# Attention with routed experts on one core: earlier stores and loads of the first unit, other work moved behind it

**Trace summary.** One profiled execution on the slowest core, in us unless ns is written; L12 is line 12 of the kernel. 1 busy time (PEld: TensorE's weight loads), 2 busy tenths in 40 slices (PEclk: granted clock), 3 DMA queues, 4 the chain that ended last, 5 costly groups with the idle time before them and its releaser, 6 DMA issues.

```text
span 616.2 us, 11885 instructions
## 1 busy us (share of the span) xinstructions
PE 510.0 (83%) x3769; PEld 215.6 (35%) x3770; DVE 446.8 (73%) x1068; ACT 410.2 (67%) x918; POOL 263.5 (43%) x534
## 2 busy tenths in 40 slices
PE   3547999889989998999899899989998834999960
PEld 1301223223222322233232223322322324999950
DVE  7689988687878787778878887888882153777650
ACT  2305888578767776787787777777777612788850
POOL 6400503235462455436355523614323142277764
PEclk9957999899999999999999999999999965999985
DMA  6445219721341152115213411531100003122200
GB/s 158 119 143 175 79 45 271 220 78 36 103 138 36 37 189 73 49 36 187 57 37 107 135 36 35 190 87 38 40 15 3 1 24 80 42 67 55 68 30 15
DMA packets 48657, 51.35 MB, mean 83 GB/s; under 512 B 8174, under 2 KB 36305, under 8 KB 48604
## 3 DMA queue, kind: packets, MB, share of 16 engines
q1 hardware_dynamic: 45756, 46.19, 25.6%
q0 software_dynamic: 2272, 4.24, 2.1%
q10 hardware_dynamic: 576, 0.27, 0.2%
HBM read 28.64 MB, written 22.00 MB: 82 GB/s over the span
## 4 chain that ended last, share of the span: by engine, by line
PE 61%; POOL 10%; DVE 9%; issue 8%; ACT 4%; DMA 4%; SPq 2%; POOLq 0%; ACTq 0%; DVEq 0%
PE ps L1269 16%; PE ps L1231 9%; PE ps L1249 7%; PE ps L1259 5%; PE ps L1487 5%; PE ps L1496 5%; DVE negm L736 4%; POOL routed L575 3%; ACT probs L1053 3%; PE ps L1343 2%; PE ps L1301 2%; DMA ks<-k_rows 2%; PE ps L1296 1%; POOL parts L517 1%; PE ps L1284 1%
## 5 line engine op out<-in xcount | busy, mean ns | idle before, releaser
L736 DVE TENSOR_REDUCE negm<-ps 128x1 f32<-128x512 f32 x480 | 312.6, 684 | 75.3 <-PE ps L1231 73.0
L1053 ACT ACTIVATE probs<-ps 128x512 f32<-128x512 f32 x512 | 278.1, 597 | 97.9 <-PE ps L1259 97.8
L1231 PE MATMUL ps<-ks,qs 64*128 64x512 bf16 x512 | 188.8, 397 | 19.9 <-DMA ks<-k_rows 12.0
L1249 PE MATMUL ps<-qs,ks 64*128 64x512 bf16 x512 | 159.7, 385 | 11.3 <-ACT probs L1053 11.3
L1259 PE MATMUL ps<-q_low,k_low 64*128 64x512 bf16 x512 | 150.9, 381 | 0.0
L1269 PE MATMUL ps<-probs,vs 128*32 128x512 f32 x1024 | 136.5, 605 | 0.0
L1231 PEld LDWEIGHTS ps<-ks,qs 64*128 64x128 bf16 x512 | 46.7, 94 | 103.6 <-DVE negm L736 43.4
L536 POOL CAST negm_p<-negm 128x16 bf16<-128x16 f32 x32 | 6.3, 195 | 135.6 <-DVE negm L736 114.7
L1163 ACT ACTIVATE rest<-ps,probs 128x128 f32<-128x128 f32 x156 | 44.9, 382 | 12.8 <-PE ps L1487 12.6
L1259 PEld LDWEIGHTS ps<-q_low,k_low 64*128 64x128 bf16 x512 | 43.9, 95 | 23.8 <-issue 0.7
L642 POOL DMA_INDIRECT out<-oT,out_number x36 | 37.4, 1038 | 15.6 <-issue 10.4
(11 more groups left out here) (176 smaller groups left out, 597.3 us busy)
## 6 DMA issues: line engine op xcount, KB each, us to landing
qs<-q_rows SPq DMA_DIRECT2D x64, 128.0 KB
ks<-k_rows SPq DMA_DIRECT2D x64, 128.0 KB
q_rows<-parts SPq DMA_DIRECT2D x14, 384.0 KB, 3.2
k_rows<-parts SPq DMA_DIRECT2D x14, 384.0 KB, 4.0
probs<-routed SPq DMA_DIRECT2D x39, 65.0 KB, 1.8
x_sb<-z SPq DMA_DIRECT2D x8, 256.0 KB, 5.5
w_sb<-w SPq DMA_DIRECT2D x1, 2048.0 KB, 9.9
q_rows<-parts SPq DMA_DIRECT2D x7, 256.0 KB, 3.5
```

What stands on the lines that cost most here:

```text
L736: V.tensor_reduce(negm[:, v % 2, i % 2, i // (2 * QB), i // 2 % QB:i // 2 % QB + 1], ps[:, max_bank(v, i), :], AX.X, ALU.max, negate=True) ...
L1053: A.activation(probs[:, GRP * (kc % 2) + head, :], ps[:, exp_bank(s, i), :], ACT.Exp, scale=SCALE)\
L1231: T.matmul(ps[:, bank, :], qs[r, g, j, P * qb:P * (qb + 1)], ks[r, g, j, :], start=True, stop=True).then_inc(sm["max_ok"], 1)
L1249: T.matmul(ps[:, exp_bank(s, i), :], ks[r, g, j, keys], qs[r, g, j, :], start=True, stop=False)
```

**Old kernel.**

- median of 3 runs: 616.23 us (615.55 to 616.98)
- profiled execution: 618.14 us, span 616.2 us
- TensorE, VectorE, ScalarE, GpSimd busy: 83%, 73%, 67%, 43% of the span
- mean granted TensorE clock: 0.943
- maxima of unit 0 begin on TensorE: 29.9 us
- maxima of unit 1 begin: 40.8 us
- unit loop begins: 50.7 us
- granted clock, 0 to 25 us; 30 to 51 us; 51 to 63 us: 1.00; 0.50 to 0.53; 0.87
- VectorE busy, 51 to 63 us; 63 to 75 us: 11.1 of 12 us; 11.4 of 12 us

**Computes.**

```python
def _L0_attn_ref(z, ln_w, ln_b, W_qkv, b_qkv, W_proj, b_proj):   # z: 8 x 512 x 128
    zn = (z - mu) / jnp.sqrt(var + 1e-05) * ln_w + ln_b
    qkv = (zn @ W_qkv + b_qkv).reshape(b, n, 3, H, DH)            # H = 16 heads of DH = 8
    scores = jnp.einsum('bhqd,bhkd->bhqk', q, k) * scale
    attn = jax.nn.softmax(scores, axis=-1)
    msa = jnp.einsum('bhqk,bhkd->bhqd', attn, v)
    return z + msa_cat @ W_proj + b_proj
x = _layernorm(x + _L0_attn_ref(x, ...), axis=-1)
x = _layernorm(x + _L0_ffn_ref(x, ...), axis=-1)                  # top-1 of 8 experts, 128 -> 512 -> 128, exact gelu
```

**Change tried.** Stores of unit 0 are issued one by one as their part is made. Two of the four loads of unit 0 are issued by ScalarE. GpSimd's clearing of `q_low`, `k_low` and `vs` comes behind its two lo parts of the second batch. VectorE's copy of the v bias comes behind the parts; the doubling of x of batches 0 and 1 and the statistics of batches 2 and 3 move into the unit loop of the first batch, at two places per step where there was one. TensorE does 16 matmuls of the identity at the start, whose result nobody reads. ScalarE takes `first_mid(0, 1)` ahead of `first_znT(1)`.

```diff
+WARM = 16
+        def load_half(eng, b, g, half):
+            for to, of in ((qs, q_rows), (ks, k_rows)):
+                eng.dma_start(to[HALF * half:HALF * (half + 1), g].rearrange("r j n -> r (j n)"),
+                              of[b, :, g].rearrange("m (d h j) n -> m d h (j n)", d=DH, h=2)[:, :, half])\
+                   .then_inc(loaded[g], 16)
...
-            sp.wait_ge(pr["lo_ok"][0], 2)
-            store_parts(0, 0, 0, 1, sm["first_out"])
+            for side, t, made in ((0, 0, "hi_ok"), (1, 0, "hi_ok"), (0, 1, "mid_ok"), (0, 2, "lo_ok"),
+                                  (1, 1, "mid_ok"), (1, 2, "lo_ok")):
+                sp.wait_ge(pr[made][0], side + 1)
+                store_part(0, 0, side, t, 0, 1, sm["first_out"])
             sp.wait_ge(sm["first_out"], STORE)
-            load(0, 0)
+            load_half(sp, 0, 0, 0)
             store_parts(0, 0, 1, NG, parts_out[0])
...
-            pool.wait_ge(sm["rstd_ok"], 2)
+            for side in range(2):
+                pool.wait_ge(pr["mid_ok"][1], side + 1)
+                pool.tensor_tensor(parts[:, 1, side, 2], rest[:, 1, side], parts[:, 1, side, 1],
+                                   ALU.subtract).then_inc(pr["lo_ok"][1], 1)
             for t in (q_low, k_low):
                 pool.memset(t[:, :, :, :, :].rearrange("p k g j n -> p (k g j n)")[:, PAIRS * S:].bitcast(U32), 0)\
                     .then_inc(sm["cleared"], 1)
...
-            for side in range(2):
-                pool.wait_ge(pr["mid_ok"][1], side + 1)
-                pool.tensor_tensor(parts[:, 1, side, 2], rest[:, 1, side], parts[:, 1, side, 1],
-                                   ALU.subtract).then_inc(pr["lo_ok"][1], 1)
...
-            dve.wait_ge(sm["weights"], WEIGHTS)
-            V.tensor_copy(bv_rep[:, :], bv_col[:, :].to_broadcast([P, P])).then_inc(sm["bv_ok"], 1)
             for par in range(2):
...
+            dve.wait_ge(sm["weights"], WEIGHTS)
+            V.tensor_copy(bv_rep[:, :], bv_col[:, :].to_broadcast([P, P])).then_inc(sm["bv_ok"], 1)
             dve.wait_ge(sm["bias_ok"], 1)
             V.tensor_tensor(bp_sb[:, :], ps[:, 0, 0:D], bp_sb[:, :], ALU.add).then_inc(sm["bias_added"], 1)
-            dve.wait_ge(sm["bias_added"], 1)
-            for b in range(2):
+
+            def twice_first(b):
                 xb = x_sb[:, QB * b:QB * (b + 1), :]
+                dve.wait_ge(sm["bias_added"], 1)
                 V.scalar_tensor_tensor(out=xb, in0=xb, scalar=2.0, in1=bp_sb[:, :]
                                        .rearrange("p (o d) -> p o d", o=1).to_broadcast([P, QB, D]),
                                        op0=ALU.mult, op1=ALU.add)
-            for b in range(2, 4):
-                z_stats(b)
+
+            def early(n):
+                if n < QB * (B - 2):
+                    z_stat(2 + n // QB, n % QB)
+                    if n % QB == QB - 1:
+                        z_aggregates(2 + n // QB)
+                elif n < QB * (B - 2) + 2:
+                    twice_first(n - QB * (B - 2))
...
                 if first:
-                    if i == 2:
-                        z_stat(4 + g, kc)
-                    if i == 3 and kc == QB - 1:
-                        z_aggregates(4 + g)
+                    if i % 2 == 0:
+                        early(2 * (QB * g + kc) + i // 2)
                     return
...
             first_mid(0, 0)
+            first_mid(0, 1)
             first_znT(1)
-            first_mid(0, 1)
             first_hi(1, 0)
             first_hi(1, 1)
+            act.wait_ge(sm["first_out"], STORE)
+            load_half(act, 0, 0, 1)
             first_mid(1, 0)
...
             pe.wait_ge(sm["ident_ok"], 5)
+            for n in range(WARM):
+                T.matmul(ps[:, MISC, 0:P], ident[:, :], ident[:, :], start=True, stop=True)
```

More of the change, by code:

```diff
@@ L297, in times, with store_part @@
                 return PARTS if t < PARTS - 1 else PARTS - 1
-            def store_parts(b, par, first, last, signal):
+            def store_part(b, par, side, t, first, last, signal):
                 rows_ = slice(GRP * DH * first, GRP * DH * last)
                 n = GRP * DH * (last - first)
-                for t in range(PARTS):
+                if side == 0:
                     sp.dma_start(q_rows[b, PARTS * t:PARTS * t + times(t), first:last].rearrange("m g c n -> (g c) m n"),
@@ L306, in store_parts @@
                                  .to_broadcast([n, times(t), S])).then_inc(signal, 16)
-                for u in range(PARTS):
-                    sp.dma_start(k_rows[b, u:u + PARTS * (times(u) - 1) + 1:PARTS, first:last]
+                else:
+                    sp.dma_start(k_rows[b, t:t + PARTS * (times(t) - 1) + 1:PARTS, first:last]
                                  .rearrange("m g c n -> (g c) m n"),
-                                 parts[rows_, par, 1, u, :].rearrange("c (o n) -> c o n", o=1)
-                                 .to_broadcast([n, times(u), S])).then_inc(signal, 16)
+                                 parts[rows_, par, 1, t, :].rearrange("c (o n) -> c o n", o=1)
+                                 .to_broadcast([n, times(t), S])).then_inc(signal, 16)
+            def store_parts(b, par, first, last, signal):
+                for side in range(2):
+                    for t in range(PARTS):
+                        store_part(b, par, side, t, first, last, signal)
             def ones(first, last):
@@ L322, in load @@
                 for half in range(2):
[L323 to L326, removed]
+                    load_half(sp, b, g, half)
             def load_low(b, first, last, signal):
```

**Estimate beforehand.** The prediction took a serial chain in the prelude (normalise, project, split, store, load, maxima) as the bound: 616.2 - 6.5 (earlier unit loop) + 2 (VectorE, first batch) = 611.7, rounded to 611.6 us; range 608.2 to 614.8 us.

**Effect.** Change in run time: -1.1%.

The changed kernel takes 608.82 us (608.13 to 611.47) beside 616.05 us (615.55 to 616.98): 7.2 us less, ratio 0.989 (0.986 to 0.992), or 4.9 to 8.8 us. The forecast was 611.6 us, in the range 608.2 to 614.8 us.

The account below looks back on a forecast made before the run.

Parts of the forecast that it names:

- GpSimd's clearing, moved away from VectorE's normalisation: Prelude: second normalisation took 6.42 us beside clearing, 1.08 before; without it and the bias copy, last part about 2.5 us earlier.
- The copy of the bias column: Prelude: its 1.9 us held back the residues together with the second normalisation; both share the 2.5 us gain.
- The 16 matmuls: Prelude projections, 3.75 us: halve, 1.9 us more, if TensorE speeds up; half counted, as the granted clock already reads 1.00.
- stores made early: Prelude: with each part stored when made, only two stores (about 0.9 us) follow the last part; about 1.8 us go.
- two loads on another queue: Prelude: two of the four loads leave the queue ahead of the other stores, saving 1.2 us.
- the charge for VectorE in the first batch: Doubling (1.75 us), eight statistics (1.7), two aggregations (0.8) enter first batch; about half of 4.2 us fits gaps, 2 us charged.
- the one gap of 0.25 us: First batch: VectorE's only idle time behind a group of maxima, in a period of 2.85 us.

**Why the prediction was right, and where its terms were off.**

The main cause of the gain: GpSimd's clearing no longer lies beside VectorE's second normalisation, so that the unit loop starts sooner. With the whole change it starts 6.7 us earlier (44.05 for 50.71 us), and more than half of that goes when the clearing alone is put back (47.74 us). Of the 6.7 us, 5.9 are left one batch later, and the measured difference is 7.2 us (4.9 to 8.8). Every loop start below is read from one trace, and the traces differ by a few tenths of a microsecond before any part of the change acts.

**The largest part is GpSimd's clearing, moved away from VectorE's normalisation.** Beside it four normalisations of 128x128 float32 took 6.42 us, without it 1.12 us. The forecast had this term, with 2.5 us for the last part of the first batch. With the clearing put back alone the loop starts 3.7 us later and the time goes to 0.995 of before from 0.989; moved alone in the old kernel it gives 2.2 us at the loop start and 0.993 (0.990 to 0.996). The 3.7 us are more than the 2.2 because the late normalisation also left TensorE idle for 3.26 us: the second batch's projections then took 3.46 us in place of 1.98, and ScalarE, which waits for them, issued its half of the first unit's loads 1.55 us behind SyncE's half. The maxima, which read PSUM, kept their pace of 1.13 us beside the same clearing (27.60, 28.73, 29.86 us) and after it (38.25, 39.38, 40.52 us). The Trainium skill, "GPSIMD Engine Reference", section "1. Specifications", says that GpSimd's SBUF interfaces are shared with VectorE, with contention for VectorE instructions in a two-port mode or with two SBUF inputs. The stretched normalisation, from SBUF to SBUF, and the unstretched maxima fit it, though no trace shows the mode of an instruction.

**The copy of the bias column was no term of its own.** The forecast counted its 1.9 us as something to move out of the way. Left in its old place with the clearing moved it took 0.23 us and ended 2.3 us before the residue could start.

**The 16 matmuls are worth 1.6 to 2.1 us in the changed kernel and nothing at the loop start of the old one.** The forecast counted half of 1.9 us, since the granted clock read 1.00 already. That column could not settle it: it reads 1.00 from 10 to 14.5 us in both kernels, while the same 128x512 float32 records take 0.94 us in one and 0.49 in the other, a ratio that fits the levels of 1.2 and 2.4 GHz. TensorE had nothing to do before the transposes in the slow case and 6.25 us of matmuls in the fast one. Without them the loop starts 2.1 us later, of which 0.5 us is an input load that came late in that trace; added alone to the old kernel they move it by 0.05 us, for there the residue waited for VectorE. The Trainium skill, "TensorE: Matmul & The Clock Gate", section "Part 1: The HAM clock gate", warns that clock events in a trace can be unreliable; the 0.94 and 0.49 us under one reading of 1.00 agree.

**Stores and second queue were over-counted.** The forecast gave 1.8 us for stores made early and 1.2 us for two loads on another queue, 3.0 us in all. With both undone the loop starts 1.6 us later and the first unit of the second batch 1.9 us. The stores brought 1.5 us of it (first load at 17.71 in place of 19.20 us). The queue did not bring the first unit in sooner: 6.9 us from first issue to first maxima on two queues, 6.7 us on one. It lets SyncE begin with the other stores 1.2 us sooner beyond those 1.5, but their issue then took 5.6 us in place of 4.9, and the second unit's load came in only 0.4 us sooner beyond the 1.5 us (33.75 in place of 35.66 us). That makes 1.9 of the 3.0 us. Another 0.35 us is lost because the chain changed hands: in the old kernel the second unit's load ended last, while now VectorE is at the first unit's maxima until 34.5 us. The Trainium skill, "DMA: Bandwidth & Descriptors", section "Issuing engines are not separate DMA queues", says that a second issuer saves only issue time; the 6.7 and 6.9 us agree.

**The reordering on ScalarE was not counted and not tested.** It takes the second mid part of the first batch ahead of the copy of the second batch's transposes. In the old kernel VectorE stood idle for 0.49 us waiting for that part, so an estimate from this wait is up to 0.5 us; no run undoes it.

The forecast for the loop start was thus 6.5 us and the trace shows 6.7, but by terms that erred both ways, so the agreement of the two is in part luck. The four undone parts add up to 8.0 us of loop start (2.1, 3.7, 0.65 and 1.6), or to 7.0 when each trace is counted from the start of its second normalisation, where the whole change gives 6.6.

**The mis-sized term is the charge for VectorE in the first batch.** The forecast charged 2 us for the doubling, eight statistics and two aggregations. ScalarE copies the maxima rows once per unit, and from the first to the fifth copy in the loop the old kernel takes 103.06 - 54.05 = 49.0 us and the new one 97.16 - 47.40 = 49.8 us: 0.75 us. Over all eight traces it is 49.0 to 49.5 us with this work in its old place and 49.7 to 50.1 us with it in the loop. VectorE had more slack than the one gap of 0.25 us that was read: the whole 0.75 us falls between the first and the third copy, and from the third to the fifth both kernels take 25.7 us. Later units of the old kernel had gaps of 0.4 to 0.55 us, and the doubling itself takes 0.68 us apiece in the loop instead of 0.88. With doubling and statistics put back the kernel took 609.68 us, the same within the intervals. Its loop started 0.65 us later, but in that trace TensorE ran the second batch's projections in 3.16 us in place of 1.98 after the same idle time, which put ScalarE's loads 0.6 us and the first maxima 0.7 us later. That part of the change is not shown to be a cause of the gain.

**What stays open** is 1.3 us. The forecast's 4.6 us (its sum gives 611.7 us, it states 611.6) were 2.6 less than the 7.2 measured, 1.25 of it from the charge above. The shift one batch later is 5.9 us. The rest is smaller than the interval, and later stretches vary between executions of like schedules: a wait for a load in the fifth unit was 3.1 us in the trace of the old kernel and 1.5 us with the 16 matmuls added and the schedule otherwise the same. Between the fifth and the sixth copy the old kernel's trace lost 3.2 us to the new one's, which is most of the 3.5 us by which the two spans differ beyond the 5.9, and no run shows this to be the change's. But the old kernel with the 16 matmuls added took 1.2 us less than without them (0.998, 0.996 to 0.999) although its loop started no sooner, so some of the open rest may be real; where these 1.2 us arise is not known.

**What to carry to other kernels.**

Before costing a stretch of serial work on VectorE, look at what GpSimd does beside it: here an SBUF operation that lasted as long as a neighbour's clearing was the neighbour's cost, and the fix was to move the clearing, not the operation. Where two causes delay the same step, removing the one that ends sooner brings nothing while the other stands, so a part that brings nothing alone is worth trying again once the wait that covered it is gone. A second issuing queue is worth at most its issue time on the first queue, only if something behind it is what ends last, and only while the engine that issues is not itself late.

**What the runs showed of the hardware.**

- TensorE's granted clock read 1.00 in the first microseconds while its records were twice as long or not according to whether the engine had worked before: 0.94 us against 0.49 us for one 128x512 float32 record.
- Two of VectorE's operations from SBUF to SBUF were stretched beside GpSimd's clearing: four normalisations of 128x128 float32 took 6.42 us against 1.12 us, a copy of 128x128 took 1.90 us against 0.23 us. The copy took 1.20 us beside GpSimd's lo parts in one trace. Reductions from PSUM kept their pace of 1.13 us.
- After the same idle time of 2.5 us and in the same code, TensorE's granted clock read 1.00 in one execution and 0.69, then 0.64, in another (15 to 20 us); four 128x512 float32 records took 1.98 and 3.16 us.
- Four loads spread over two queues landed no sooner than on one: 6.9 us against 6.7 us from first issue to first use. ScalarE took 1.2 to 1.5 us to issue its first load in four traces, SyncE 0.67 us.
